# A patch-attention layer: two low-part subtractions moved from VectorE to GpSimd, the softmax's maximum and sum kept in PSUM, and the projection's first half placed one group of products earlier

## What was changed

`one` (the softmax's maximum and sum) lies in the unused end of the two banks of the logits; the pooled values stay in PSUM (`psx`) and not in `sums`. `x_lo` and `y_lo` are issued by GpSimd. On TensorE, `project(t, 0)` comes after the second group of products in place of the third. VectorE's `res_add(t, 0)` goes ahead of `softmax_out`, and `store_res` ahead of `bias_res` on GpSimd. Waits are set to match.

```diff
-        one = sb("one", [P, 2, NF])
+        one = psl[:, :, NA // 2:NA // 2 + NF]
...
             def load_x
                 for a in range(2):
+                    if a == 1:
+                        wait(sp, s_c, lin(t, 4, -16))
...
         gpsimd:
+            def x_lo(t):
+                k = ring(t, 2)
+                wait(pool, s_xh, lin(t, 1, 1))
+                nc.gpsimd.tensor_tensor(halves(xl, k), by_parity(k), halves(xh, k).bitcast(F32),
+                                        ALU.subtract).then_inc(s_lo, 1)
+            def y_lo(t):
+                wait(pool, s_yh, lin(t, 1, 1))
+                nc.gpsimd.tensor_tensor(yl[:], y_columns(t), yh[:].bitcast(F32), ALU.subtract).then_inc(s_yl, 1)
...
             def sum_slab
-                wait(pool, s_pl, lin(t, 1, -1))
+                wait(pool, s_um, lin(t, 1, -1))
...
             def step(t):
                     load_res(t)
+                if present(t + 3):
+                    x_lo(t + 3)
                 if present(t + 4):
                     less_mean(t + 4)
                 if present(t + 5):
                     sum_slab(t + 5)
                 if present(t + 6):
                     load_slab(t + 6)
                 if present(t + -1):
                     wait(pool, s_ra, lin(t, 2))
                 if present(t):
-                    bias_res(t)
+                    y_lo(t)
                 if present(t + -1):
                     store_res(t + -1)
+                if present(t):
+                    bias_res(t)
...
         tensor:
             def logits
-                wait(pe, s_sm, lin(t, SM, 1 - SM))
+                wait(pe, s_sm, lin(t, SM))
             def transpose_slab
-                wait(pe, s_pu, lin(t, 1))
+                wait(pe, s_pl, lin(t, 1))
             def step
                     v_group(t + 2, 0)
                     v_group(t + 2, 1)
-                    v_group(t + 2, 2)
                 if here:
                     project(t, 0)
                 if ahead:
+                    v_group(t + 2, 2)
                     v_group(t + 2, 3)
                     v_group(t + 2, 4)
...
         scalar, pool_out:
-                    last = nc.scalar.activation(sums[:, k, a * P:(a + 1) * P], psx[:, a * P:(a + 1) * P], ACT.Identity,
+                    last = nc.scalar.activation(psx[:, a * P:(a + 1) * P], psx[:, a * P:(a + 1) * P], ACT.Identity,
...
         vector, step:
-                if present(t + 3):
-                    x_lo(t + 3)
                 if behind:
                     res_add(t + -1, 1)
-                if here:
-                    y_lo(t)
                 if present(t + 3):
                     softmax_in(t + 3)
                 if present(t + 4):
                     pooled_lo(t + 4)
+                if here:
+                    res_add(t, 0)
                 if present(t + 3):
                     softmax_out(t + 3)
-                if here:
-                    res_add(t, 0)
```

More of the change, by code:

```diff
@@ L147, in build @@
             "p (a i j c) -> p a i j c", a=2, i=3, j=3)
-        avgm = one[:].rearrange("p q f -> p (q f)")[:, 0:P]
+        avgm = tl[:, 0:P]
         wpt = vtok[:, 2, 5:7].rearrange("p q c -> p (q c)").rearrange("p (a c) -> p a c", a=2)
@@ L254, in y_columns, with halves, by_parity @@
             return y3[:, :, 0:2 + k:1 + k, 1:1 + 2 * P]
+        def halves(a, k):
+            lead = a[:, k]
+            return bass.AP(lead.tensor, lead.offset, [list(lead.ap[0]), list(lead.ap[1]), [ODD, 2], [1, P]])
+        def by_parity(k):
+            return xraw[:, k].rearrange("p a r (l e) -> p (a r) e l", e=2)
         block = ctx.enter_context(nc.Block())
@@ L422, in step @@
                 if present(t):
-                    bias_res(t)
+                    y_lo(t)
                 if present(t + -1):
                     store_res(t + -1)
+                if present(t):
+                    bias_res(t)
             run(pool, step)
+            pool.wait_ge(s_yh, NT + 1)
+            nc.gpsimd.tensor_tensor(yl[:, :, 1], y3[:, :, 1, 1:1 + 2 * P], yh[:, :, 1].bitcast(F32),
+                                    ALU.subtract).then_inc(s_yl, 1)
             pool.wait_ge(s_rs[0], res_dmas(NT - 2))
@@ L559, in _ @@
             last.then_inc(s_pj, 1)
[L561 to L567, removed]
         @block.scalar
@@ L610, in pool_out @@
             def pool_out(t):
-                k, b = ring(t, 2), image(t)
+                b = image(t)
                 wait(act, s_um, lin(t, 1, 1))
@@ L618, in pool_out @@
                 wait(act, s_pu, lin(t, 1, 1))
-                nc.scalar.activation(ph[:], sums[:, k].rearrange("p (a i) -> p a i", a=2), ACT.Copy).then_inc(s_ph, 1)
+                nc.scalar.activation(ph[:], psx[:, 0:2 * P].rearrange("p (a i) -> p a i", a=2), ACT.Copy).then_inc(s_ph, 1)
             def y_hi(t):
@@ L706, in over_q @@
                 return a.unsqueeze(1).broadcast_to([P, Q, NF])
[L708 to L712, removed]
             def pooled_lo(t):
-                k = ring(t, 2)
                 wait(dve, s_ph, lin(t, 1, 1))
-                nc.vector.tensor_tensor(pl[:], sums[:, k].rearrange("p (a i) -> p a i", a=2), ph[:].bitcast(F32), ALU.subtract).then_inc(s_pl, 1)
+                nc.vector.tensor_tensor(pl[:], psx[:, 0:2 * P].rearrange("p (a i) -> p a i", a=2), ph[:].bitcast(F32), ALU.subtract).then_inc(s_pl, 1)
             def softmax_in(t):
@@ L753, in y_out @@
                 nc.vector.tensor_copy(y3[:, :, 0:3 - k:2 - k, rows], y[:, :, 1:3]).then_inc(s_ye, 1)
-            def y_lo(t):
-                wait(dve, s_yh, lin(t, 1, 1))
-                nc.vector.tensor_tensor(yl[:], y_columns(t), yh[:].bitcast(F32), ALU.subtract).then_inc(s_yl, 1)
             def res_add(t, h):
@@ L785, in step @@
                     pooled_lo(t + 4)
+                if here:
+                    res_add(t, 0)
                 if present(t + 3):
                     softmax_out(t + 3)
-                if here:
-                    res_add(t, 0)
             run(dve, step)
-            dve.wait_ge(s_yh, NT + 1)
-            nc.vector.tensor_tensor(yl[:, :, 1], y3[:, :, 1, 1:1 + 2 * P], yh[:, :, 1].bitcast(F32),
-                                    ALU.subtract).then_inc(s_yl, 1)
             dve.wait_ge(s_rb, NT + 1)
```

## The program it belongs to

```python
pooled = mean of each 2x2 block of gn(x)
a = softmax((pooled @ attn_w.T + attn_b).reshape(B, h*w, heads, 9, 9) * scale, axis=-1)
v[:, p] = unfold(gn(x), 3, 1, 2)[:, p] @ conv_w[p]          # one matrix for each of 9 offsets
o = einsum('bnlpq,bnlqd->bnlpd', a, v)                      # 32 channels per head
y = fold(o) @ proj_w.T + proj_b                             # overlapping patches are added up
return x + y
```

## The kernel as it stood

| what | value |
|---|---|
| time, median of 3 runs | 5062.11 us (5056.97 to 5084.25) |
| the profiled execution: its time, its span | 5072.15 us, 5070.4 us |
| busy share of the span | TensorE matmul 83%, VectorE 83%, GpSimd 45%, ScalarE 39% |
| L757, y_lo on VectorE, 1024 elements | 256 times, mean 2704 ns |
| L711, x_lo on VectorE, 1024 elements | 1222 ns in the stretch 2500 to 3500 us |
| L739, multiply by the reciprocal sum, 648 elements | 256 times, mean 2071 ns (2.5 to 4.1 us beside GpSimd's L376 and L379) |
| L729, subtract the maximum, 648 elements | 833 ns in the stretch 2500 to 3500 us, with GpSimd idle |
| L757 in the stretch 2500 to 3500 us | 56 times, so a step takes 17.9 us |
| L508, one half of the projection (12 matmuls) | 2508.64 to 2510.07, 1.43 us |
| L455, one group of six 512-wide products | 1.40 us, a pitch of 0.23 us |
| L249, five DMA issues of move_v on ScalarE's queue | 5.0 to 6.7 us, just before y_hi |

### Profiler output for the unedited kernel

The page is one execution under the profiler, slowest core; times in us unless marked ns, Lnnn a source line. Parts: engine busy times, 40 slices in busy tenths (PEclk is TensorE's granted clock), DMA queues, the critical chain, the costliest instruction groups (busy, mean ns, idle before and its releaser), DMA issues.

```text
span 5070.4 us, 154336 instructions
## 1 busy us (share of the span) xinstructions
PE 4215.8 (83%) x59924; PEld 3679.9 (73%) x59924; DVE 4213.6 (83%) x5969; ACT 1967.1 (39%) x3849; POOL 2259.8 (45%) x1809
## 2 busy tenths in 40 slices
PE   0003999998998988989989989999899999999997
PEld 0003887877887877878778777888777888877876
DVE  8987888888887888888888888888887887888886
ACT  0002444444444434444444444444444444444442
POOL 0002454444554544544544544454444445444542
PEclk9999999999999999999999999999999999999999
DMA  9785888888888877888878878888888888888885
GB/s 369 320 340 168 230 240 227 227 223 224 232 238 222 228 212 216 231 223 223 230 218 224 231 219 223 224 239 235 219 225 225 226 241 239 236 227 226 229 225 162
DMA packets 1000863, 1180.73 MB, mean 233 GB/s; under 512 B 416581, under 2 KB 863945, under 8 KB 995785
## 3 DMA queue, kind: packets, MB, share of 16 engines
q1 hardware_dynamic: 715400, 607.59, 41.2%
q0 software_dynamic: 110656, 402.70, 24.4%
q10 hardware_dynamic: 174080, 160.50, 15.1%
HBM read 627.02 MB, written 220.18 MB: 167 GB/s over the span
## 4 chain that ended last, share of the span: by engine, by line
DVE 23%; PE 23%; issue 19%; SPq 14%; ACT 9%; ACTq 8%; DMA 5%; DVEq 1%; POOL 0%
PE psv L455 8%; ACTq L249 8%; PE psp L508 7%; PE psc L498 6%; SPq L249 6%; SPq L311 5%; DVE one L727 5%; DMA agvg<-in_x 4%; ACT yh L624 3%; DVE one L735 3%; DVE tl L729 3%; DVE tl L724 3%; DVE yl L757 2%; SPq L291 2%; PE psl L482 2%
## 5 line engine op out<-in xcount | busy, mean ns | idle before, releaser
L498 PE MATMUL psc<-agvg 126*32 126x78 f32 x40960 | 1124.1, 255 | 256.4 <-DVE y L753 221.1
L498 PEld LDWEIGHTS psc<-agvg 126*32 126x32 f32 x40960 | 997.9, 114 | 416.4 <-DVE y L753 285.0
L455 PE MATMUL psv<-wvh,xl 128*128 128x256 f32 (+1 forms) x3072 | 1098.8, 358 | 121.5 <-ACT vtok L596 75.5
L455 PE MATMUL psv<-wvl,xh 128*128 128x256 f32 (+1 forms) x3072 | 1042.7, 339 | 0.0
L455 PE MATMUL psv<-wvh,xh 128*128 128x256 f32 (+1 forms) x3072 | 1040.4, 339 | 0.0
L398 POOL TENSOR_TENSOR res<-res,pb 128x1024 f32<-128x1024 f32 (+1 forms) x256 | 611.6, 2389 | 650.5 <-DVE res L765 649.8
L757 DVE TENSOR_TENSOR yl<-y,yh 128x1024 fp32r<-128x1024 f32 x256 | 692.3, 2704 | 239.6 <-ACT yh L624 239.6
L624 ACT ACTIVATE yh<-y 128x1024 fp32r<-128x1024 f32 x256 | 273.0, 1067 | 1470.3 <-PE psp L508 1119.9
L391 POOL DMA_DIRECT2D res<-in_x x254 | 183.7, 723 | 1403.4 <-DMA out_y<-res 1340.8
L455 PEld LDWEIGHTS psv<-wvh,xl 128*128 128x128 f32 x3072 | 580.2, 189 | 314.0 <-ACT vtok L602 149.7
L508 PE MATMUL psp<-wph,yl 128*128 128x256 f32 x2052 | 624.8, 304 | 13.6 <-DVE yl L757 9.1
(11 more groups left out here) (81 smaller groups left out, 7359.4 us busy)
## 6 DMA issues: line engine op xcount, KB each, us to landing
agvg<-in_x SPq DMA_DIRECT2D x32, 4096.0 KB, 12.1
slab<-in_x POOLq DMA_DIRECT2D x256, 512.0 KB, 6.9
xraw<-in_x SPq DMA_DIRECT2D x512, 256.0 KB, 5.1
res<-in_x POOLq DMA_DIRECT2D x254, 512.0 KB
out_y<-res POOLq DMA_DIRECT2D x254, 512.0 KB, 5.6
agvg<-vtok ACTq DMA_DIRECT2D x1024, 126.0 KB
agvg<-vtok SPq DMA_DIRECT2D x1024, 126.0 KB
scr_probs<-tl SPq DMA_DIRECT2D x256, 324.0 KB
```

Of the source, the lines that this page charges most:

```text
L455: last = nc.tensor.matmul(psv[:, bank, at * C:(at + n) * C], x_part[:, k, 2 * a + row, first:first + P], w_part[:, a, ki, kj].rearrange("p ...
L498: last = nc.tensor.matmul(psc[part, s % 2, n // 4, 3 * GR * (g - g0):3 * GR * (g - g0 + 1)], vg[0:KP, k, g, n * HD:(n + 1) * HD], probs[:, n],
```

## Timing with the edit

Slower: a run takes 6.0% more time than it did.

The changed kernel takes 5371.75 us (median of 4 runs, 5364.60 to 5376.42) against 5062.85 us for the kernel before (4 runs): a ratio of 1.060, 95% interval 1.057 to 1.063. It is 309 us slower, where 48 us slower was predicted, and lies outside the stated range.

A forecast was written before the change was run, and what follows sets the result against it. The prediction took a ring through GpSimd's two subtractions as the bound: 2.0 + 10.3 + 1.4 + 4.2 = 17.9 us, about 18.1 with delays; 0.2 us more over 256 steps is some 55 us, giving 5110 us, range 4950 to 5220.

The forecast's parts named there:

- The direction: Whole kernel: slower with chance 0.55, within 0.5% 0.15, faster by over 0.5% 0.30.
- the ring: Loop through x's high part, GpSimd's list up to y_lo, and TensorE: 17.9 us, about 18.1 with delays.
- the sum's last: TensorE after y_lo: the projection's first half (1.43 us) and the three remaining groups of products (4.2 us).
- VectorE would be relieved: VectorE's work per step falls from some 16 us to some 11 us, no bound; TensorE's combine wait goes.
- multiply by the reciprocal sum: VectorE's long multiply: with the sum in PSUM, probably about 1.2 us of it comes off VectorE.

## Review

### Why the prediction was wrong in size

**The direction and the ring were right.** The prediction said that GpSimd's two new subtractions close a ring: the last group of products ends, ScalarE rounds x (2.0 us), GpSimd goes through x_lo, less_mean, the slab sums, a DMA issue and y_lo (10.3 us), TensorE does half a projection and three groups (5.6 us). It put this at 18.1 us a step. The steps of the changed kernel without a slow clock take 18.16 us, and x_lo and y_lo take 2.43 and 2.37 us for the assumed 2.39 us. Against the 17.84 us of before the ring costs 82 us, where 55 us was said; 15 us of the difference is that the prediction read its 17.9 us a step from a stretch of 1000 us.

**The step that failed was the sum's last: it took TensorE's part of the ring at the full clock.** The prediction said that TensorE would wait in the projection for y_lo, and left it at that. The wait is one gap of 2.2 us a step, and behind it the granted clock falls to 1.2 GHz in 143 of 255 steps. The projection and the products that follow lie on the ring, so what they lose is lost by the step: 19.70 us in place of 18.16 us. That is the main cause of the measured outcome: 221 of 309 us by the count of steps, 0.87 us each over 255. It was a term that the sum left at nothing, though the kernel before already ran at a mean clock of 0.981, and its 45 steps that met the lower level took 19.65 us on average. With 16 useless matmuls in the gap, all else equal, the granted clock went from 0.950 to 0.995 and the time from 5371.8 to 5189.3 us. A longer gap made it worse: with 0.72 us more on the ring the gap was 3.0 us, the clock 0.923 and the time 5709.0 us, with 243 steps hit. The Trainium skill, page "TensorE: Matmul & The Clock Gate", section "HAM oscillation — how this bites in real kernels", tells of such a loop, where a wait in each turn sets the clock back in each turn. The traces here agree in kind, with the numbers above; they show it at waits of 2.2 us, where the page's example has DMA waits of 3 to 5 us.

**That VectorE would be relieved was right, and its size nearly so.** The prediction put VectorE's work at some 16 us a step before and 11 us after; the stretch from 500 to 4800 us shows 14.9 us (3586.6 us busy in 4300 us, at 17.84 us a step) and 10.1 us (2273.0 us, at 19.03 us a step). Its multiply by the reciprocal sum went from 2.07 to 0.83 us as expected. Moving the softmax's maximum and sum into PSUM, and nothing else, brought the kernel before from 5042.5 to 4833.7 us. There 168 of the 256 multiplies ran beside a GpSimd addition or subtraction and all took 0.83 us, where in the kernel before, with both inputs in SBUF, the 176 that did took 2.63 us on average and the 80 others 0.83 us. In the changed kernel itself the multiply hardly meets these (once in 256), but the subtraction of the maximum ran from 2502.08 to 2502.91 us while GpSimd's y_lo ran from 2501.54 to 2503.90 us. The Trainium skill says the same from the other side: "GPSIMD Engine Reference", section "1. Specifications", names contention with VectorE instructions that have two SBUF inputs. So the gain of this part of the change was real, and turned from a wait for VectorE into a wait for GpSimd.

**It is the place on the ring that costs most, and not GpSimd's load as such.** With x_lo alone back on VectorE the kernel took 4859.3 us, 512 us less; GpSimd's list then starts without waiting for the rounded x, and y_lo waits for its own input. With only the third group of products put back ahead of the projection, and GpSimd as busy as in the changed kernel, it took 5050.9 us: 1.4 us leaves the ring and the gap shrinks, with a granted clock of 0.991. It did not go to the 16.8 us a step that the first ring allows, as a second one was close behind: y_lo, the store of the result, some 6 us until it lands, the next load's issue, x_lo. Moving that issue behind x_lo as well took the landing off and put 0.72 us on the first ring: 17.53 us a step and 5001.6 us.

**The chain of waits misleads here.** In the changed kernel it puts 23% of the span on the landing of the store. But GpSimd waits for x_hi after that landing (1.8 us in one step, 3.4 us in the next), and in the changed kernel taking the landing out of x_lo's way, with its issue moved behind x_lo, gave no gain (5709.0 us, with 0.72 us more on the ring). What ends last is read from the idle time directly before x_lo.

What stays open: the ring with both the third group back and the landing out of the way at no cost was not measured. What the clock alone costs at an unchanged amount of work was not measured either; filling the gap with 16 matmuls, net of their own cost, gave back 182 us.

### What to carry to other kernels

Before moving work to a less busy engine, add up the closed loop that the work joins: everything that stands in front of it in that engine's list counts, not the operation alone. Here x_lo, 2.4 us of work and a wait for the rounded x in front of y_lo, cost 512 us with the lower clock that it brought, on an engine that was 45% busy. Then ask where TensorE will wait: one gap of 2 us a step can bring the lower clock behind it, and where the matmuls behind it are on the loop their slowdown counts in full. Here it cost 0.87 us a step, and the longer loop itself 0.32 us. Test the parts of a change apart: the part in PSUM alone was a gain of 3.6%.

### What the runs showed of the hardware that I had not expected

- A gap of 2.2 us in each step of 18 us lowered TensorE's granted clock in 56% of the steps (143 of 255), one of 3.0 us in 95% (243 of 255). With 0.8 us (186.1 us in 234 waits, in the kernel with the third group of products back ahead of the projection and the residual's load issued behind x_lo) the mean granted clock was 0.993, and with 1.0 us (245.1 us in 240 waits, with x_lo back on VectorE) 0.992.
- Over all eight traces, from 520 to 4800 us, each idle gap of TensorE of 0.3 us or more, and how many of them had a half-level stretch (one in which the granted clock was 1.2 GHz) begin within the gap or in the 4 us behind it:

| gap, us | gaps | with a half-level stretch |
|---|---|---|
| 0.3 to 1.2 | 1484 | 0 |
| 1.2 to 1.6 | 148 | 2 |
| 1.6 to 2.0 | 105 | 28 |
| 2.0 to 2.4 | 229 | 139 |
| 2.4 to 3.1 | 248 | 229 |
| over 3.1 | 21 | 20 |

All 411 half-level stretches there have such a gap of 1.2 us or more.

- Matmuls without a use can pay: 4064 more of them, 1.9 us a step, and 182 us less time.
- GpSimd's addition of 1024 elements takes 2.4 us in both kernels: 2393 ns before, with VectorE's two-operand y_lo beside it in 248 steps, and 2400 ns after, without it; y_lo took 2.75 us on average in those 248 steps and 1.23 us in the two without GpSimd beside it. GpSimd's addition of 256 elements took 1.21 us beside VectorE's two-SBUF-operand multiply (114 times in the kernel before), and 0.74 us on average in the changed kernel, while the multiply went from 2.63 us beside GpSimd down to 0.83 us. VectorE is the one that loses most.
- Between GpSimd's last addition to the slab and the DMA issue behind it there are mostly 0.65 us in which it does nothing, in every kernel here (in at least 230 of 255 steps, and 0.30 us in 15).
